# Session rows of a recommender kernel gathered by quarters, each with its own semaphore, and transposed beside their products

**Profile.** One profiled execution on the slowest core, in us unless ns is written; L12 is line 12 of the kernel. 1 busy time (PEld: TensorE's weight loads), 2 busy tenths in 40 slices (PEclk: granted clock), 3 DMA queues, 4 the chain that ended last, 5 costly groups with the idle time before them and its releaser, 6 DMA issues.

```text
span 1316.2 us, 14820 instructions
## 1 busy us (share of the span) xinstructions
PE 1074.9 (82%) x4444; PEld 599.4 (46%) x4444; DVE 783.8 (60%) x1244; ACT 495.0 (38%) x763; POOL 476.0 (36%) x438
## 2 busy tenths in 40 slices
PE   1475758585489969975679997799989999999997
PEld 0232324242234424433244443344446777777774
DVE  4133334342247727764999999999986544444442
ACT  0143334342235415542246654366662212122122
POOL 6767667775554745534930007800000000000000
PEclk9787889897889979996889999899989999999998
DMA  4999987979888997854112331122320221110110
GB/s 79 121 134 113 114 132 135 114 112 91 131 112 193 141 138 155 183 92 96 64 64 96 109 114 64 64 96 96 119 106 0 68 68 50 51 68 34 68 38 1
DMA packets 49918, 125.83 MB, mean 96 GB/s; under 512 B 13903, under 2 KB 16869, under 8 KB 49899
## 3 DMA queue, kind: packets, MB, share of 16 engines
q0 software_dynamic: 11520, 23.62, 27.2%
q1 hardware_dynamic: 34059, 86.26, 19.0%
q10 hardware_dynamic: 4320, 15.73, 3.0%
HBM read 93.96 MB, written 31.53 MB: 95 GB/s over the span
## 4 chain that ended last, share of the span: by engine, by line
PE 50%; DVE 12%; POOL 12%; DMA 11%; issue 10%; ACT 4%; SPq 1%; DVEq 0%; POOLq 0%; ACTq 0%
PE ps L609 17%; PE ps L495 13%; POOL work L384 12%; PE ps L508 9%; DMA work<-in_emb_item,ids_now 7%; PE ps L639 3%; DMA layer_h_T<-h 3%; DVE h L968 3%; DVE work L964 2%; PE ps L615 2%; DVE XH L1035 2%; ACT h_hi L727 2%; PE ps L500 2%; DVE work L958 2%; DVE work L956 2%
## 5 line engine op out<-in xcount | busy, mean ns | idle before, releaser
L495 PE MATMUL ps<-work,wx 128*64 128x512 f32 x1440 | 370.4, 653 | 12.1 <-DMA work<-session_x_T 8.1
L384 POOL DMA_INDIRECT work<-in_emb_item,ids_now x312 | 313.7, 1006 | 122.8 <-issue 103.3
L495 PEld LDWEIGHTS ps<-work,wx 128*64 128x64 f32 x1440 | 100.6, 148 | 214.1 <-issue 210.6
L508 PE MATMUL ps<-h_hi,wh_lo 128*128 128x512 f32 x360 | 157.9, 439 | 37.2 <-ACT h_hi L727 37.0
L485 PE MATMUL ps<-ident,work 128*128 128x128 f32 x240 | 44.7, 316 | 136.0 <-DMA work<-in_emb_item,ids_now 114.2
L508 PE MATMUL ps<-h_hi,wh_hi 128*128 128x512 f32 x360 | 145.7, 405 | 0.0
L950 DVE SCALAR_TENSOR_TENSOR work<-ps,bhh,XH 128x512 f32<-128x512 f32 x60 | 44.9, 749 | 157.1 <-ACT XH L707 157.1
L609 PE MATMUL ps<-x_hi,w_lo 128*128 128x512 f32 x330 | 131.1, 397 | 0.4 <-DVE w_lo L1083 0.4
L508 PE MATMUL ps<-h_lo,wh_hi 128*128 128x512 f32 x360 | 127.7, 410 | 3.6 <-DVE h_lo L973 3.6
L609 PE MATMUL ps<-x_lo,w_hi 128*128 128x512 f32 x330 | 129.2, 392 | 0.0
L609 PE MATMUL ps<-x_hi,w_hi 128*128 128x512 f32 x330 | 129.0, 391 | 0.0
(11 more groups left out here) (161 smaller groups left out, 1538.4 us busy)
## 6 DMA issues: line engine op xcount, KB each, us to landing
work<-layer_h_T SPq DMA_DIRECT2D x60, 512.0 KB, 3.9
session_x_T<-work ACTq DMA_DIRECT2D x30, 512.0 KB, 7.5
layer_h_T<-h SPq DMA_DIRECT2D x120, 128.0 KB
w1r<-in_w SPq DMA_DIRECT2D x16, 960.0 KB, 4.8
work<-session_x_T SPq DMA_DIRECT2D x28, 512.0 KB, 7.9
work<-in_emb_item,ids_now POOLq DMA_INDIRECT x312
act_rows<-small_ids SPq DMA_DIRECT2D x60, 64.0 KB, 9.1
w2r<-in_w SPq DMA_DIRECT2D x17, 128.0 KB, 2.1
```

The costliest lines, as they stand in the source:

```text
L384: pool.indirect_dma_start(dst, None, table, bass.IndirectOffsetOnAxis(ap=idx.bitcast(U32), axis=0)).then_inc(done, 16)
L495: last = nc.tensor.matmul(bank[f * H:(f + 1) * H, c, :], wx[l][:, f, g, :], src[:, par, f ^ swap, c * CW:(c + 1) * CW], start=True, stop=( ...
L508: return nc.tensor.matmul(bank, w[:, l, g, :], rhs[:, c, :], start=start, stop=stop, skip_group_check=True)
```

**Old kernel.**

| what | value |
|---|---|
| median of 3 runs | 1314.45 us (1313.72 to 1316.47) |
| the profiled execution's own span | 1316.2 us |
| TensorE busy | 1074.9 us, 82% |
| VectorE, ScalarE, GpSimd busy | 783.8, 495.0, 476.0 us |
| gathers of L384 into the ring | 312, 1006 ns each; idle before them 122.8 us |
| TensorE's idle time before transposes (L485), ended by gathers | 125.5 us, 12 times |
| granted TensorE clock, 29 to 377 us | 0.80 to 0.87 by stretch |
| the same, 377 to 460 us | 0.98 |
| chain of waits, wait for `session_x_T` at 400.53 us | 13.12 us |

**Reference program.**

```
sess = concatenate([emb_item[past_interactions_sess], emb_act[past_actions_sess]], axis=2)   # 1024 x 30 x 256
sess = bigru_layer(sess, wih0, whh0, ...)     # H = 64 in each direction
sess = bigru_layer(sess, wih1, whh1, ...)
pooled_sess = max(sess, axis=1)
# one step of one direction
r = sigmoid(p[:, :H] + h @ whh[:H].T + bhh[:H]);   z = sigmoid(p[:, H:2H] + h @ whh[H:2H].T + ...)
n = tanh(p[:, 2H:] + r * (h @ whh[2H:].T + ...));  h = (1 - z) * n + z * h
...   # then other features, two normalisations, two dense layers, a sigmoid
```

**Modification.** Each quarter of each ring slot has a semaphore of its own. The gathers of a pair are issued in the order in which the quarters are used, and each group of four waits only until the same quarter of pair j - 2 was transposed. TensorE transposes two quarters of step S directly before the products of that half of step S, where it used to transpose pair S + 1. ScalarE evacuates quarters 2 and 3 of step S between the activations of half 0, and quarters 0 and 1 of step S + 1 between those of half 1. The ids of a pair go through four slots, and GpSimd's loop holds four pairs.

```diff
-        s_gath = [sem(f"pair_gathered{i}") for i in range(2)]
+        s_gath = [[sem(f"quarter{q}_gathered{i}") for q in range(4)] for i in range(2)]
...
-            def gather_pair(j, par, first=False):
-
-                nc.gpsimd.tensor_copy(ids_now[:, par, :], ids_ok[:, bass.ds(j * (2 * BT), 2 * BT)]).then_inc(s_now, 1)
+            def gather_pair(j, par, slot, first=False):
+
+                nc.gpsimd.tensor_copy(ids_now[:, slot, :], ids_ok[:, bass.ds(j * (2 * BT), 2 * BT)]).then_inc(s_now, 1)
                 pool.wait_ge(s_now, j + 1)
                 pool.sem_inc(s_tick_pool, 1)
-                for f in range(2):
-                    for b in range(BT):
-                        gather(ring[:, par, f, b, :], ids_now[:, par, f * BT + b:f * BT + b + 1], d["emb_item"],
-                               s_gath[par])
-
-            gather_pair(0, 0)
-            gather_pair(1, 1)
-            with pool.Fori(1, PAIRS // 2) as i:
-                for u in range(2):
-                    j = i * 2 + u
-                    pool.wait_ge(s_t, (j - 1) * 4)
-                    gather_pair(j, u)
-            pool.wait_ge(s_t, (PAIRS - 2) * 4)
-            gather_pair(PAIRS - 1, 0)
+                for q in range(4):
+                    if not first:
+                        pool.wait_ge(s_t, (j - 2) * 4 + q + 1)
+                        pool.sem_inc(s_tick_pool, 1)
+                    half, f = q // 2, q % 2
+                    for b in range(4 * half, 4 * half + 4):
+                        gather(ring[:, par, f, b, :], ids_now[:, slot, f * BT + b:f * BT + b + 1], d["emb_item"],
+                               s_gath[par][q])
+
+            gather_pair(0, 0, 0, True)
+            gather_pair(1, 1, 1, True)
+            with pool.Fori(0, (PAIRS - 3) // 4) as i:
+                for u in range(4):
+                    gather_pair(i * 4 + 2 + u, u % 2, (u + 2) % 4)
+            gather_pair(PAIRS - 1, 0, 2)
...
             def transpose_quarter(q, par, w_gath, w_ev):
 
-                if q == 0:
-                    pe.wait_ge(s_gath[par], w_gath)
+                pe.wait_ge(s_gath[par][q], w_gath)
                 pe.wait_ge(s_ev, w_ev)
...
+            def step_with_transposes(S, par, w_gath, own):
+
+                for c in range(C):
+                    for q in (2 * c, 2 * c + 1):
+                        transpose_quarter(q, par, w_gath, S * 4 + q + 1)
+                    if c == 0:
+                        pe.wait_ge(s_oh, S + 1)
+                    pe.wait_ge(s_ev, S * 4 + 2 * c + 3)
+                    x_product(0, c, par, S * 2 + c, xe)
+                    h_product(0, c, S * 2 + c, own)
...
-            with pe.Fori(0, OWN // 2) as i:
+            pe.wait_ge(s_oh, 1)
+            pe.wait_ge(s_ev, 3)
+            x_product(0, 0, 0, 0, xe)
+            h_product(0, 0, 0, 0)
+            for q in (2, 3):
+                transpose_quarter(q, 0, 64, q + 1)
+            pe.wait_ge(s_ev, 5)
+            x_product(0, 1, 0, 1, xe)
+            h_product(0, 1, 1, 0)
+            step_with_transposes(1, 1, 64, 0)
+            with pe.Fori(1, OWN // 2) as i:
                 for u in range(2):
-                    S = i * 2 + u
-                    w_gath = (i + (u + 1) // 2 + 1) * 256
-                    pe.wait_ge(s_oh, S + 1)
-                    for c in range(C):
-
-                        pe.wait_ge(s_ev, S * 4 + 2 * c + 3)
-                        x_product(0, c, u, S * 2 + c, xe)
-
-                        if c == 1:
-                            transpose_quarter(1, 1 - u, w_gath, S * 4 + 6)
-                        h_product(0, c, S * 2 + c, 0)
-                        transpose_quarter(2 * c, 1 - u, w_gath, S * 4 + 2 * c + 5)
-                    transpose_quarter(3, 1 - u, w_gath, S * 4 + 8)
-
+                    step_with_transposes(i * 2 + u, u, i * 64 + 64, 0)
+
+            for q in range(2):
+                transpose_quarter(q, 0, 64 * 8, OWN * 4 + q + 1)
+            pe.wait_ge(s_oh, OWN + 1)
+            pe.wait_ge(s_ev, OWN * 4 + 3)
+            pe.wait_ge(s_t1, 2 * OWN + 1)
+            x_product(0, 0, 0, 2 * OWN, xe)
+            h_product(0, 0, 2 * OWN, 1)
+            for q in (2, 3):
+                transpose_quarter(q, 0, 64 * 8, OWN * 4 + q + 1)
             pe.wait_ge(s_ev, 4 * PAIRS + 1)
-            pe.wait_ge(s_t1, 2 * OWN + 1)
-
-            for S in range(OWN, FROM_DRAM):
-                pe.wait_ge(s_oh, S + 1)
-                for c in range(C):
-                    x_product(0, c, 0, S * 2 + c, xe, S - OWN)
-                    h_product(0, c, S * 2 + c, 1)
+            x_product(0, 1, 0, 2 * OWN + 1, xe)
+            h_product(0, 1, 2 * OWN + 1, 1)
...
                     gates(0, 0, S * 2)
-                    act.wait_ge(s_xd[1 - u], (i + (u + 1) // 2) * 32 + 1)
+                    evacuate(S, 2, u)
+                    new(0, 0, S * 2)
+                    high(0, 0, S * 2)
+                    evacuate(S, 3, u)
+                    store_pair(S, u)
+                    gates(0, 1, S * 2 + 1)
+                    act.wait_ge(s_xd[1 - u], (i + u) * 32 + 1)
                     evacuate(S + 1, 0, 1 - u)
-                    new(0, 0, S * 2)
+                    new(0, 1, S * 2 + 1)
+                    high(0, 1, S * 2 + 1)
                     evacuate(S + 1, 1, 1 - u)
-                    high(0, 0, S * 2)
-                    gates(0, 1, S * 2 + 1)
-                    evacuate(S + 1, 2, 1 - u)
-                    new(0, 1, S * 2 + 1)
-                    evacuate(S + 1, 3, 1 - u)
-                    high(0, 1, S * 2 + 1)
-                    store_pair(S + 1, 1 - u)
```

More of the change, by code:

```diff
@@ L96, in rec_kernel @@
         ids_ok = sb("ids_ok", [P, NCOL * BT], I32)
-        ids_now = sb("ids_now", [P, 2, 2 * BT], I32)
+        ids_now = sb("ids_now", [P, 4, 2 * BT], I32)
         other = sb("other", [P, B])
@@ L523, in h_product @@
                 part(wh_hi, h_lo, 1, ps_z[:, c, :], stop=True).then_inc(s_pz, 1)
-            for q in range(4):
-                transpose_quarter(q, 0, 256, q + 1)
+            def step_with_transposes(S, par, w_gath, own):
[7 more added lines that the diff above has]
+                    h_product(0, c, S * 2 + c, own)
@@ L545, in _ @@
-            pe.wait_ge(s_ev, 4 * PAIRS + 1)
-            pe.wait_ge(s_t1, 2 * OWN + 1)
-            for S in range(OWN, FROM_DRAM):
-                pe.wait_ge(s_oh, S + 1)
-                for c in range(C):
-                    x_product(0, c, 0, S * 2 + c, xe, S - OWN)
-                    h_product(0, c, S * 2 + c, 1)
+            pe.wait_ge(s_oh, 1)
[3 more added lines that the diff above has]
+            for q in (2, 3):
+                transpose_quarter(q, 0, 64, q + 1)
@@ new lines, in _ @@
+            pe.wait_ge(s_ev, 5)
[3 more added lines that the diff above has]
+            with pe.Fori(1, OWN // 2) as i:
+                for u in range(2):
+                    step_with_transposes(i * 2 + u, u, i * 64 + 64, 0)
+            for q in range(2):
+                transpose_quarter(q, 0, 64 * 8, OWN * 4 + q + 1)
+            pe.wait_ge(s_oh, OWN + 1)
+            pe.wait_ge(s_ev, OWN * 4 + 3)
+            pe.wait_ge(s_t1, 2 * OWN + 1)
@@ new lines, in _ @@
+            x_product(0, 0, 0, 2 * OWN, xe)
+            h_product(0, 0, 2 * OWN, 1)
+            for q in (2, 3):
+                transpose_quarter(q, 0, 64 * 8, OWN * 4 + q + 1)
+            pe.wait_ge(s_ev, 4 * PAIRS + 1)
+            x_product(0, 1, 0, 2 * OWN + 1, xe)
+            h_product(0, 1, 2 * OWN + 1, 1)
+            pe.wait_ge(s_oh, PAIRS + 1)
+            for c in range(C):
+                x_product(0, c, 0, PAIRS * 2 + c, xe, 1)
+                h_product(0, c, PAIRS * 2 + c, 1)
@@ L730, in _ @@
             nc.scalar.activation(prime[:, 15:16], ones[0:1, :], ACT.Sigmoid)
-            for q in range(4):
+            for q in range(2):
                 evacuate(0, q, 0)
-            store_pair(0, 0)
             act.wait_ge(s_oth, 80)
@@ L774, in _ @@
             gates(0, 0, 2 * OWN)
-            chain_steps(0, OWN // 2, T // 2 - 1)
+            evacuate(OWN, 2, 0)
+            new(0, 0, 2 * OWN)
+            high(0, 0, 2 * OWN)
+            evacuate(OWN, 3, 0)
+            store_pair(OWN, 0)
+            gates(0, 1, 2 * OWN + 1)
+            for N in range(2 * OWN + 1, 2 * OWN + 4):
+                turn(0, N % 2, N)
+            chain_steps(0, OWN // 2 + 1, T // 2 - 1)
             last_steps(0, T // 2)
```

**Estimate beforehand.** The prediction took the serial chain of a step's two halves, not GpSimd's gather issue, as the limit, at 25.6 us a step. It added about 20 of 24 us of later handover, giving 1334 us, between 1298 and 1353.

**Outcome.** Change in run time: +4.2%.

| | before | after |
|---|---|---|
| median | 1315.46 us (1313.72 to 1316.84, 4 runs) | 1372.53 us (1360.97 to 1373.92, 4 runs) |
| ratio, 95% interval | | 1.0415 (1.0381 to 1.0449) |
| the profiled execution's own span | 1316.2 us | 1372.1 us |
| step 14 begins its input product | 377.31 us | 420.83 us |
| step 16 begins its input product | 401.85 us | 458.04 us |

The change makes the kernel about 57 us slower, by 4.15%. The last rows say where: everything is lost before step 16 begins, 56.2 us, and nothing after it.

What follows compares the result with a forecast made beforehand.

Steps and rivals of the forecast that it cites:

- the direction: Whole kernel: slower, chance 0.76; faster had 0.19 and within 0.2% had 0.05.
- an undisturbed half of the kernel before: Recurrent chain: product to h at 220.19 us, plus copy 0.62 and evacuation 0.60, gives 11.2 us a half, 22.4 a step.
- The idle time before each product: TensorE in each half step: would idle 2 to 3 us before each input product.
- the size of the slow product: Input product after idling: 4.36 or 5.39 us instead of 2.80; 1.6 us more makes a half 12.8, a step 25.6.
- The start: Step 0: starts about 6 us earlier, at 30 us, so step 14 begins near 388 us.
- What was given back: After step 14's last quarter, near 401 against 376.6: about 20 of 24 us added, as less crowded transfers may give some back.
- What the gathers could give: GpSimd's gather issue: little time to save, as it waited for TensorE only 7 times, 11.8 us in all.

**Why the direction was right and the size wrong.**

**The main cause.** The changed kernel is slower (1372.53 against 1315.46 us) because the new order makes the two halves of a step run one after the other. One half's input product waits for an evacuation which ScalarE executes only after the other half's h has been formed and copied. TensorE idles for that evacuation in every half, and its granted clock was 0.75 in the mean there, against 0.78 to 0.87 before. A half takes 13.7 us and a step 27.4 us, where the gathers had held the kernel before to 24.4 us a step. This is shown: with the evacuation moved ahead of that copy, and nothing else, the kernel took 0.9946 times the time of the kernel before; with the new order alone and whole-pair gathers it took 1.039 times; with quarter gathers alone and the old order it took 1.0004 times.

**The mechanism, forecast and found.** The prediction took an undisturbed half of the kernel before, added copy and evacuation, and got 11.2 us. With matmuls without use in TensorE's waits, the order unchanged, the half measured 11.14 us. The idle time before each product, forecast at 2 to 3 us, was 2.8 to 3.0 us in nearly every half. The Trainium skill, "PSUM — Partial Sum Buffer", section "Engine vs sequencer instructions", calls ScalarE's queue strict FIFO. The trace agrees: in the changed kernel a quarter of a pair was turned by 240.50 us, and its evacuation started at 242.77 us, behind the copy that had waited for h.

**The step that failed: the size of the slow product.** The prediction put the cost of TensorE's idling at 1.6 us a half, from a product of 4.36 us in the trace of before, which stood behind only 0.69 us of idling; another row there showed 5.39 us after 3.22 us, nearer to the 2 to 3 us it expected here. Measured were 5.2 to 5.4 us in every half behind the first, 2.4 us or more above 2.80. So a step took 27.4 us and not 25.6: 14 x 1.8 = 25 us of the miss, 14 x 2 x 0.8 = 22 of them the product itself. The granted clock was 0.75 in the mean of the stage, a mix of its two levels, 1.2 and 2.4 GHz; the matmuls that kept TensorE busy raised it to 0.97 (65 to 229 us) and 1.00 (229 to 340 us), brought the product back to 2.80 us and gave back about 45 us. A step then took 24.4 us, as in the kernel before, although its halves still followed each other. The clock's low level is thus the larger part of the loss, but it is a consequence of the order: with the evacuation moved ahead of the copy the loss was gone without those matmuls. The Trainium skill, "TensorE: Matmul & The Clock Gate", Part 1, says that "the default state is throttled, and activity releases the throttle"; the trace agrees, as the same twelve matmuls took 5.2 us behind the waits and 2.80 us behind matmuls.

**The start.** The prediction let step 0 begin at 30 us, since its first quarters land early. It began at 37.16 us, against 36.37 before, after 15.40 us of waiting for the one-hot rows of step 0. That is 7 us of the miss. The trace of before already had this limit, as VectorE formed these rows only from 35.62 to 36.10 us (start us, us, instruction):

```profile
35.62 0.48 DVE L943 TENSOR_SCALAR onehot<-act_rows,cmp_act 64x1024 bf16<-64x1024 bf16 x1 [11.96 <-DMA act_rows<-small_ids]
```

**What was given back.** Of 24 us by which the last quarter would be handed over later, the prediction kept 20 and trusted less crowded transfers for the rest. Transfers did get quicker (a pair's store landed in a median of 4.6 us, against 7.7 before), but the 4 us did not come. With the 25 us of the slower steps and the 7 us of the start that is about 36 of the 38.5 us by which the forecast was too low. The last quarter came 57 us later than before (its evacuation started at 433.89 us, against 376.66), and step 16 began 56.2 us later: 42.7 us from the rate of fourteen steps, 0.8 from the start, 6.4 from the second half of step 14, which had become a serialised half too, 2.5 from its slow product and 3.8 from action rows queued behind the load of the stored pairs. From step 16 on both kernels take 914 us.

**What the gathers could give.** The prediction saw little to save there, 11.8 us of GpSimd's waits. With quarter gathers and the old order step 14 began 10.0 us earlier than in the trace of the kernel before, but step 16 9.6 us later, and the kernel took the same time (ratio 1.0004). In that run the transfers landed 12 to 15 us later than in the changed kernel; VectorE waited 74.1 us for stores of h, and step 16 waited 11.83 us for its action rows. That the DMA engines are the next limit is read from their busy share, 0.93 to 1.00 in the runs whose chain was fast, and from the landing times; no run changed the transfers' size or number, so that stays open.

**What to carry to other kernels.**

When work is moved next to its consumer, write down for each engine what now stands ahead of it in program order: a copy that waits for the end of the other half's chain makes two overlapping halves into one serial chain. Count the clock with it: in the changed kernel waits of 1.4 and 3.0 us in each half came with slow products, and filling them gave back about 45 of the 57 us. Before a resource is freed, look at what its users may then crowd: with slots freed by quarters and the old order, the stores landed 12 to 15 us later than in the changed kernel, and the 10 us won by step 14 were gone by step 16.

**What the runs showed of the hardware that was not expected.**

- With two waits in a half of 13.7 us, 1.41 and 2.98 us, every input product took 5.2 us for the whole stage, at a mean granted clock of 0.75. With waits of 1.41 and 0.76 us, after the evacuation was moved ahead of the copy, the product fell to 2.79 us in some halves and stayed at 4.28 to 4.49 us in others (228 to 353 us). With matmuls in the waits it was 2.80 us after 0.67 and 0.81 us of idling.
- GpSimd's gathers of 128 rows (64 KB) landed in a median of 5.1 us in the changed kernel, where GpSimd waited 68.9 us for slots (171 gathers in 320 us), and in 17.7 us with quarter gathers and the old order, where it waited 9.8 us for them (174 in 270 us); the stores of ScalarE's queue went from 4.6 to 19.7 us, though both kernels store the same.
